# First batches' rows ahead of bulk loads and constants, and new instruction orders, in a gated mLSTM, head attention and expert mixture kernel

**Trace summary.** The page is one execution under the profiler, slowest core; times in us unless marked ns, Lnnn a source line. Parts: engine busy times, 40 slices in busy tenths (PEclk is TensorE's granted clock), DMA queues, the critical chain, the costliest instruction groups (busy, mean ns, idle before and its releaser), DMA issues.

```text
span 398.2 us, 8522 instructions
## 1 busy us (share of the span) xinstructions
PE 318.1 (80%) x3230; PEld 259.3 (65%) x3244; DVE 279.7 (70%) x667; ACT 118.5 (30%) x254; POOL 124.0 (31%) x197
## 2 busy tenths in 40 slices
PE   0573896766874899889979998999899688795976
PEld 0442663655673688678858886887688566573764
DVE  6548626548545877897788879778977877574555
ACT  1165442742232341134132423322341223120110
POOL 4395714176904500450242036004501340100100
PEclk9995776858886999999999999999999989989889
DMA  4941831293259039625923493368149124903000
GB/s 127 288 133 25 241 57 37 79 81 57 26 141 77 29 52 138 54 59 127 82 57 48 124 74 81 29 143 46 54 73 130 14 40 123 77 30 54 0 28 26
DMA packets 138345, 31.43 MB, mean 79 GB/s; under 512 B 120497, under 2 KB 136113, under 8 KB 138305
## 3 DMA queue, kind: packets, MB, share of 16 engines
q1 hardware_dynamic: 137808, 30.76, 48.8%
q10 hardware_dynamic: 496, 0.13, 0.1%
HBM read 20.05 MB, written 10.49 MB: 77 GB/s over the span
## 4 chain that ended last, share of the span: by engine, by line
PE 51%; DVE 16%; ACT 9%; DMA 8%; POOL 6%; issue 5%; SPq 3%; another core or an unknown queue 1%; DVEq 0%; POOLq 0%; ACTq 0%
PE bank_o L1331 7%; PE w L1187 7%; PE bank_x L1168 5%; PE bank_x L1170 4%; PE bank_x L1169 4%; PE w L1176 4%; PE bank_m L1318 3%; PE w L1348 3%; PE w L1168 3%; DMA o_dram<-work 2%; PE w L1169 2%; PE w L1170 2%; DVE fbs L885 2%; DMA q_grp<-q_dram 2%; DMA x_all<-in_x 2%
## 5 line engine op out<-in xcount | busy, mean ns | idle before, releaser
L1148 DVE SCALAR_TENSOR_TENSOR work<-bank_x,gate,work 128x256 f32<-128x256 f32 x128 | 61.6, 481 | 18.1 <-PE bank_x L1170 14.7
L1168 PE MATMUL bank_x<-we_hi,h_hi 128*128 128x512 f32 x128 | 54.7, 428 | 3.1 <-DVE work L1148 3.1
L1170 PE MATMUL bank_x<-we_hi,h_lo 128*128 128x512 f32 x128 | 51.6, 403 | 0.0
L1169 PE MATMUL bank_x<-we_lo,h_hi 128*128 128x512 f32 x128 | 51.2, 400 | 0.0
L657 POOL TENSOR_TENSOR off<-off,wg_b 128x264 f32<-128x264 f32 x8 | 5.7, 708 | 124.8 <-ACT hm L831 124.8
L1331 PEld LDWEIGHTS bank_o<-vals,cell 128*128 128x128 f32 x256 | 33.2, 206 | 2.6 <-DVE cell L1059 0.9
L1331 PE MATMUL bank_o<-vals,cell 128*128 128x33 f32 x256 | 32.7, 285 | 1.3 <-DVE cell L1059 0.7
L1168 PEld LDWEIGHTS bank_x<-we_hi,h_hi 128*128 128x128 f32 x128 | 24.6, 193 | 12.2 <-DVE work L1148 5.1
L1187 PE MATMUL w<-kv_all,q_grp 128*32 128x128 f16 (+1 forms) x768 | 24.9, 295 | 7.6 <-DMA q_grp<-q_dram 5.5
L1170 PEld LDWEIGHTS bank_x<-we_hi,h_lo 128*128 128x128 f32 x128 | 24.5, 192 | 5.6
L1187 PEld LDWEIGHTS w<-kv_all,q_grp 128*32 128x32 f16 (+1 forms) x768 | 20.9, 112 | 10.9 <-DMA q_grp<-q_dram 6.1
(11 more groups left out here) (244 smaller groups left out, 779.9 us busy)
## 6 DMA issues: line engine op xcount, KB each, us to landing
kv_dram<-kv_nat SPq DMA_DIRECT2D x8, 512.0 KB, 3.7
kv_all<-kv_dram SPq DMA_DIRECT2D x64, 64.0 KB, 4.4
vals<-in_ctx SPq DMA_DIRECT2D x16, 128.0 KB, 3.8
we_raw<-in_L_ffn_We SPq DMA_DIRECT2D x2, 1024.0 KB, 7.8
work<-in_x SPq DMA_DIRECT2D x8, 256.0 KB, 2.8
q_dram<-q_nat SPq DMA_DIRECT2D x8, 256.0 KB, 3.2
q_grp<-q_dram SPq DMA_DIRECT2D x8, 256.0 KB, 6.3
o_dram<-work SPq DMA_DIRECT2D x32, 64.0 KB, 4.2
```

Source lines behind the costliest of these rows:

```text
L1148: dve.scalar_tensor_tensor(out=acc[:, j, :], in0=bank_x[k % 2][:, u * D:(u + 1) * D], scalar=gate[:, j, ex:ex + 1], in1=(base if ex == 0 e ...
L1168: pe.matmul(dst, a_hi, b_hi, start=start, stop=False, skip_group_check=True)
L1169: pe.matmul(dst, a_hi, b_lo, start=False, stop=False, skip_group_check=True)
L1170: return pe.matmul(dst, a_lo, b_hi, start=False, stop=stop, skip_group_check=True)
```

**Starting point.**

| measure | value |
|---|---|
| median of 3 runs | 399.65 us |
| profiled execution | 400.13 us |
| its span | 398.2 us |
| TensorE busy | 318.1 us (80%) |
| VectorE busy | 279.7 us (70%) |
| ScalarE busy | 118.5 us (30%) |
| GpSimd busy | 124.0 us (31%) |
| mean granted clock of TensorE | 0.914 |

**Task.**

```python
# x, ctx: (8, 256, 256) fp32; g_xattn, g_ffn scalars
x = x + tanh(g_xattn[0]) * xattn(layernorm(x), ctx, ctx, ...)   # mLSTM cell, 8 heads of 32
x = x + tanh(g_ffn[0]) * ffn(layernorm(x), ...)

# mLSTM cell, per batch
ig = (concat(q, k, v) @ igate_w.T + igate_b).T
fg = (concat(q, k, v) @ fgate_w.T + fgate_b).T
cs = cumsum(log_sigmoid(fg), axis=1)
log_D = where(tril, cs[:, :, None] - cs[:, None, :], -inf) + ig[:, None, :]
m = max(log_D, axis=-1)                          # the row maxima
C = einsum('hsd,htd->hst', qh, kh) / sqrt(DH) * exp(log_D - m)
normalizer = maximum(abs(C.sum(-1)), exp(-m))
h = layernorm(einsum('hst,htd->hsd', C / (normalizer + EPS), vh)) * ln_scale

# ffn
h = rmsnorm(x, gamma1)
q = h @ Wq + bq;  k, v = split((h @ Wdown + bdown) @ Wup + bup)   # 16 heads of 16
att = softmax(einsum('bthd,btgd->bthg', q, k) / 4)                # across heads, per token
x = x + einsum('bthg,btgd->bthd', att, v) @ Wo + bo
h2 = rmsnorm(x, gamma2);  gate = softmax(h2 @ Wg + bg)            # 8 experts
return x + einsum('btd,edf,bte->btf', h2, We, gate)
```

**Change tried.** SyncE loads both first x blocks before their contexts, then the second pair, and the third and fourth pair only after the first gate rows; weights follow the first decay operands. The constants of `m_rows` are set with two selects at the start, and the other constants follow the second normalisation. VectorE splits the maxima right after the scans, and the clearing of `kv_all` and `pt` is a piece of its own (`zero`). Every HEAD and ORDER is another list; GpSimd waits for the end of its own results for one more batch.

```diff
-PE_ORDER = [("X3", 4), ("oT", 3), ("X4", 4), ("past", 1), ("wo", 3), ("pv1", 1), ("X5", 4), ("X6", 4), ("X7", 4),
-            ("h2T", 3), ("sc_a", 2), ("sc_b", 2), ("gate", 3), ("arg0", 0), ("pt_a", 2), ("state", 0), ("lgT", 3),
-            ("qk0", 0), ("pt_b", 2), ("val_a", 2), ("val_b", 2), ("X0", 3), ("hT", 1), ("X1", 3), ("arg1", 0),
-            ("down", 1), ("q", 1), ("kv", 1), ("pv0", 0), ("X2", 3), ("qk1", 0)]
+PE_ORDER = [("kv", 2), ("X2", 4), ("pv0", 1), ("X3", 4), ("oT", 3), ("qk1", 1), ("past", 1), ("X4", 4), ("wo", 3),
+            ("pv1", 1), ("X5", 4), ("X6", 4), ("X7", 4), ("h2T", 3), ("sc_a", 2), ("sc_b", 2), ("gate", 3), ("X0", 3),
+            ("pt_a", 2), ("arg0", 0), ("lgT", 3), ("pt_b", 2), ("val_a", 2), ("val_b", 2), ("hT", 1), ("X1", 3),
+            ("state", 0), ("qk0", 0), ("down", 1), ("q", 1), ("arg1", 0)]
-PE_HEAD = [("gw", 0), ("xT", 0), ("ctxT", 0), ("ctxT", 1), ("gates", 0), ("ctxT", 2), ("xT", 1), ("ctxT", 3),
-           ("gates", 1), ("xT", 2), ("rowT", 0), ("gates", 2), ("arg0", 0), ("state", 0), ("qk0", 0), ("xT", 3),
...
+PE_HEAD = [("ctxT", 0), ("gw", 0), ("xT", 0), ("gates", 0), ("ctxT", 1), ("rowT", 0), ("ctxT", 2), ("xT", 1),
+           ("arg0", 0), ("gates", 1), ("state", 0), ("qk0", 0), ("ctxT", 3), ("arg1", 0), ("pv0", 0), ("xT", 2),
...
-DVE_HEAD = [("start", 0), ("stat", 0), ("xn", 0), ("stat", 1), ("xn", 1), ("stat", 2), ("row_abs", 0), ("stat", 3),
-            ("row_scan", 0), ("xn", 2), ("row_m", 0), ("bias", 0), ("xn", 3), ("score0", 0), ("mask", 0),
...
+DVE_HEAD = [("start", 0), ("stat", 0), ("xn", 0), ("stat", 1), ("xn", 1), ("row_abs", 0), ("row_scan", 0),
+            ("row_m", 0), ("stat", 2), ("zero", 0), ("xn", 2), ("stat", 3), ("mask", 0), ("score0", 0), ("bias", 0),
...
-SP_HEAD = [("start", 0), ("gates", 0), ("weights", 0), ("rows0", 0), ("we", 0), ("vals", 0), ("bias", 0), ("x", 0),
-           ("rows", 0), ("vals", 1), ("gates", 1)]
+SP_HEAD = [("start", 0), ("gates", 0), ("pairs", 0), ("rows0", 0), ("weights", 0), ("vals", 0), ("we", 0), ("x", 0),
+           ("bias", 0), ("vals", 1), ("rows", 0), ("x", 1), ("gates", 1)]
...
                 for b in range(2):
                     sp.dma_start(x_all[:, b], tok(x[b])).then_inc(xin[b], 16)
+                for b in range(2):
                     sp.dma_start(c_all[:, b], tok(ctx_in[b])).then_inc(cin[b], 16)
+                load_pairs(1, 2)
                 sp.wait_ge(consts, 1)
                 load_vals(0)
-                for i in range(1, B // 2):
+
+            def load_pairs(first, last):
+
+                for i in range(first, last):
...
                 made(pool.memset(m_rows[:, :, :], 0.0))
+                made(pool.memset(minus_one[:, :], -1.0))
+                pool.wait_ge(const_chain, n)
+                made(pool.affine_select(out=m_rows[0:SLOPE, :, :],
+                                        in_=minus_one[0:SLOPE, :].unsqueeze(2).to_broadcast([SLOPE, NH, S]),
+                                        compare_op=ALU.is_ge, fill=0.0, base=0, pattern=[[-3, NH], [0, S]],
+                                        channel_multiplier=1))
+                pool.wait_ge(const_chain, n)
+                made(pool.affine_select(out=m_rows[0:SLOPE, :, :], in_=m_rows[0:SLOPE, :, :],
+                                        compare_op=ALU.is_ge, fill=0.0, base=2, pattern=[[3, NH], [0, S]],
+                                        channel_multiplier=-1))
 
             def more_consts():
 
+                pool.wait_ge(p_xn, 2)
...
-                for k in range(3):
-                    pool.wait_ge(const_chain, n)
-                    made(pool.affine_select(out=m_rows[0:SLOPE, :, :], in_=m_rows[0:SLOPE, :, :],
-                                            compare_op=ALU.not_equal, fill=-1.0, base=-k,
-                                            pattern=[[-3, NH], [0, S]], channel_multiplier=1))
...
-                    half = NG * T8 * 4 * H // 2
-                    dve.memset(kv_all[:, 0:half].bitcast(mybir.dt.uint32), 0).then_inc(grp_zeroed, 1)
+                if piece == "zero" and b == 0:
+                    dve.memset(kv_all[:, 0:KV_HALF].bitcast(mybir.dt.uint32), 0).then_inc(grp_zeroed, 1)
+                if piece == "zero" and b == 1:
+                    dve.memset(kv_all[:, KV_HALF:].bitcast(mybir.dt.uint32), 0).then_inc(kv_zeroed, 1)
+                    dve.memset(pt_hi[:, :, :], 0.0)
+                    dve.memset(pt_lo[:, :, :], 0.0).then_inc(pt_zeroed, 1)
```

More of the change, by code:

```diff
@@ L30 @@
-PE_TAIL = []
[L31 to L40, removed]
@@ L41 @@
-ACT_TAIL = []
[L42 to L46, removed]
@@ L47 @@
-DVE_HEAD = [("start", 0), ("stat", 0), ("xn", 0), ("stat", 1), ("xn", 1), ("stat", 2), ("row_abs", 0), ("stat", 3),
-            ("row_scan", 0), ("xn", 2), ("row_m", 0), ("bias", 0), ("xn", 3), ("score0", 0), ("mask", 0),
-            ("score1", 0), ("cell", 0), ("x1", 0), ("norm", 0), ("score0", 1), ("mask", 1), ("row_abs", 1),
-            ("hT_lo", 0), ("dt_lo", 0), ("q_lo", 0), ("kv_lo", 0), ("row_scan", 1), ("score1", 1), ("row_m", 1)]
-DVE_TAIL = []
-POOL_ORDER = [("off", 1), ("rms", 3), ("rs_a", 1), ("keys", 0), ("en", 0), ("rs_b", 1), ("y", 1)]
@@ new lines @@
+PE_HEAD = [("ctxT", 0), ("gw", 0), ("xT", 0), ("gates", 0), ("ctxT", 1), ("rowT", 0), ("ctxT", 2), ("xT", 1),
[3 rows of a table added]
+           ("past", 1), ("pv1", 1), ("rowT", 1)]
+PE_TAIL = []
+ACT_ORDER = [("kv_hi", 2), ("pv_out0", 1), ("oT_hi", 3), ("past_out", 1), ("pv_out1", 1), ("h2", 3), ("h2_hi", 3),
+             ("lg_t", 3), ("soft_a", 2), ("soft_b", 2), ("pt_hi_a", 2), ("exp0", 0), ("pt_hi_b", 2), ("hT_hi", 1),
+             ("lg_exp", 3), ("dt_hi", 1), ("q_hi", 1), ("exp1", 0)]
+ACT_HEAD = [("gw", 0), ("x_out", 0), ("ctx_out", 0), ("gates_out", 0), ("tanh", 0), ("row_exp", 0), ("row_wg", 0),
+            ("ctx_out", 1), ("x_out", 1), ("ctx_out", 2), ("row_out", 0), ("exp0", 0), ("exp1", 0), ("pv_out0", 0),
+            ("past_out", 0), ("pv_out1", 0), ("ctx_out", 3), ("x_out", 2), ("weights", 0), ("exp0", 1),
+            ("gates_out", 1), ("hT_hi", 0), ("x_out", 3), ("dt_hi", 0), ("q_hi", 0), ("exp1", 1), ("gates_out", 2),
+            ("gates_out", 3), ("kv_hi", 0), ("pv_out0", 1), ("we_hi", 0), ("past_out", 1), ("row_exp", 1),
+            ("pv_out1", 1), ("row_wg", 1), ("row_out", 1), ("soft_a", 0), ("soft_b", 0), ("pt_hi_a", 0), ("exp0", 2),
+            ("pt_hi_b", 0), ("we_hi", 1)]
@@ new lines @@
+ACT_TAIL = []
+DVE_ORDER = [("E2", 4), ("oT_lo", 3), ("score1", 1), ("E3", 4), ("E4", 4), ("x2", 3), ("base", 3), ("E5", 4),
+             ("E6", 4), ("cell", 1), ("h2_lo", 3), ("x1", 1), ("max_a", 2), ("max_b", 2), ("E7", 4), ("norm", 1),
+             ("pt_lo_a", 2), ("sum_a", 2), ("pt_lo_b", 2), ("sum_b", 2), ("o_a", 2), ("o_b", 2), ("lg_max", 3),
+             ("hT_lo", 1), ("mask", 0), ("gate", 3), ("score0", 0), ("dt_lo", 1), ("E0", 3), ("q_lo", 1), ("E1", 3),
+             ("kv_lo", 1)]
@@ new lines @@
+DVE_HEAD = [("start", 0), ("stat", 0), ("xn", 0), ("stat", 1), ("xn", 1), ("row_abs", 0), ("row_scan", 0),
+            ("row_m", 0), ("stat", 2), ("zero", 0), ("xn", 2), ("stat", 3), ("mask", 0), ("score0", 0), ("bias", 0),
+            ("score1", 0), ("zero", 1), ("cell", 0), ("x1", 0), ("norm", 0), ("xn", 3), ("hT_lo", 0), ("mask", 1),
+            ("score0", 1), ("dt_lo", 0), ("q_lo", 0), ("kv_lo", 0), ("score1", 1), ("row_abs", 1), ("row_scan", 1),
+            ("row_m", 1)]
+DVE_TAIL = []
@@ L57 @@
+POOL_ORDER = [("rs_b", 2), ("y", 2), ("off", 1), ("rms", 3), ("rs_a", 1), ("en", 0), ("keys", 0)]
+POOL_HEAD = [("start", 0), ("rstd", 0), ("rstd", 1), ("consts", 0), ("row_a", 0), ("rstd", 2), ("en", 0), ("keys", 0),
+             ("rstd", 3), ("off", 0), ("rs_a", 0), ("en", 1), ("keys", 1), ("rs_b", 0), ("w_lo", 0), ("y", 0),
+             ("we_lo", 0), ("off", 1), ("rs_a", 1), ("en", 2), ("row_a", 1), ("keys", 2), ("rs_b", 1), ("y", 1),
+             ("we_lo", 1)]
 POOL_TAIL = []
-SP_ORDER = [("qkv", 2), ("rows", 1), ("vals", 0), ("x", 0), ("out", 4), ("o", 2)]
@@ L59 @@
-SP_HEAD = [("start", 0), ("gates", 0), ("weights", 0), ("rows0", 0), ("we", 0), ("vals", 0), ("bias", 0), ("x", 0),
-           ("rows", 0), ("vals", 1), ("gates", 1)]
+SP_ORDER = [("o", 3), ("qkv", 2), ("vals", 0), ("rows", 1), ("x", 0), ("out", 4)]
+SP_HEAD = [("start", 0), ("gates", 0), ("pairs", 0), ("rows0", 0), ("weights", 0), ("vals", 0), ("we", 0), ("x", 0),
+           ("bias", 0), ("vals", 1), ("rows", 0), ("x", 1), ("gates", 1)]
 SP_TAIL = []
@@ L106, in build @@
     NX = NJ * E // EC
+    KV_HALF = NG * T8 * 4 * H // 2
     QSCALE = float(DH) ** -0.5
@@ L129, in build @@
         minus_half = sb("minus_half", [P, 4])
+        minus_one = sb("minus_one", [P, NH], BF16)
         zero_col = sb("zero_col", [P, 1])
@@ L476, in run @@
                     start()
+                if piece == "pairs":
+                    load_pairs(2, B // 2)
                 if piece == "gates":
@@ L650, in run @@
```

(8 more changed lines are left out.)

**Predicted.** The prediction took TensorE to bound the steady part and one first-batch chain the first 40 us; savings of 5 to 7 us there, counted as 6.5 us in all with nothing for the steady order, gave 393.0 us, range 387.0 to 399.0.

**After the run.** The kernel now needs 4.6% more time.

The kernel after takes 418.38 us (417.31 to 419.6, four runs), against 399.57 us for the kernel before beside it: a ratio of 1.0458, with a 95% interval of 1.0399 to 1.0516. Its profiled execution took 417.31 us, with a span of 415.4 us, 17.2 us more than before.

What follows compares the result with a forecast made beforehand.

Steps and rivals of the forecast that it cites:

- an earlier first batch should be kept to the end: Whole periods follow the first batch, so its gain should last to the end, minus waits for weights that load later.
- one chain: In the first 40 us, one chain for the first batch, from x load through gate rows to maxima, sets the end.
- The sum of 5 to 7 us for the first batch: In the first 40 us, the savings on the first batch's chain were to add up to 5 to 7 us.
- Both x blocks loaded first, and the second pair's contexts out of the way of the first gates: At the start: x ahead of contexts saves 0.7 us; second pair's context transposes and eviction moved away save 1 to 2 us.
- Maxima split at once: After the row scans: splitting the row maxima without first normalising the third pair saves 2.3 us, plus small gaps.
- Weight copies out of the way of the exponential: On ScalarE: weight copies ahead of the first decay exponential move behind the first cells, saving about 1 us.
- VectorE's clear: In the first 40 us: VectorE's 3.47 us clear leaves this stretch, but was only partly on the chain.
- Late weights: Waits for weights that now load later were to reduce the first batch's gain; no separate size was given.
- The stated way to the other side: In the steady part: the new order adds a 1 us wait per period, 8 us over eight periods, giving about 401 us.
- TensorE bounds the steady part: In the steady part: TensorE, busy 37.33 of 40 us, is the bound and leaves little to win.

**Why the prediction was wrong.**

**The outcome and its cause.** The forecast was 393 us from an earlier first batch; measured were 418.38 us for 399.57, 4.6% slower. The main cause is the new HEAD lists, each engine's order of pieces in the fill: with only these put back (and with them the places of the clears and of the bulk loads), and the new steady orders, first loads and constants kept, the kernel took 398.56 us (ratio 0.9973, interval 0.9932 to 1.0014). What they do first of all is make the second group's gate rows, which batches 2 to 7 need, late: the group's first row operation moved from 68.48 to 90.14 us. TensorE's list has that group's transposes ahead of the first batch's scores, and the third batch's decay matmul ahead of the rest of the first batch's softmax, so the scores went from 89.87 to 102.81, that matmul from 92.80 to 114.61, and the load of the first batch's attention output from 110.50 to 127.67, which is the 17.2 us by which the span grew. With this group's pieces put as early among the first batch's as before, on every engine, and the loads of the second batch's decay operands kept ahead of its gate loads on SyncE, the kernel took 407.67 us, so some 11 of the 18.8 us came with these pieces; the rest is lost in the first batch's own steps.

**The step that failed** is "an earlier first batch should be kept to the end": the first batch was expected 5 to 7 us earlier, and every later batch with it. It took one chain as the only one. The first stage prepares two groups, and moving one ahead on in-order lists moves the other back. With the second group's work on GpSimd alone put earlier (the a rows' split ahead, half of the expert weights' split last) the time fell to 410.14 us. When the first batch's keys and values were then also stored earlier, but the second group's rows thereby delayed by 9.8 us, it rose to 415.79 us.

**The sum of 5 to 7 us for the first batch** was too large even at its own point. The first decay matmul came 2.84 us earlier (39.86 for 42.70), its exponential 3.48 us (40.72 for 44.20).
- Both x blocks loaded first, and the second pair's contexts out of the way of the first gates (0.7 and 1 to 2 us): nothing. The contexts, now behind both x blocks, became the load that TensorE waits for first (13.48 us), and the eviction of the first gates began 0.7 us late, at 23.02 for 22.31.
- Maxima split at once (2.3 us): from that eviction to the loads of the maxima were 12.75 us for 14.51, 1.8 us less, so that they left at 35.77 for 36.82. The split itself, now beside GpSimd's split of the a rows, took 2.84 us (32.90 to 35.74) for 1.80 (34.99 to 36.79).
- Weight copies out of the way of the exponential (about 1 us): nothing, as they were not in it. In the kernel before they end at 41.86, ahead of the decay matmul at 42.70, and ScalarE then idles 2.34 us until the first exponential at 44.20. From decay matmul to exponential were 1.50 us before and 0.86 after, with matmuls of 0.39 for 0.61 us.
- What was not in the sum: before, the third pair's gate matmuls stood between the rows and the decay matmul on TensorE. Now the second pair's gates come behind it, and from the loads of the maxima to the decay matmul are 4.09 us for 5.88, 1.8 us less.

The lines of the kernel before on which the last two rest:

```profile
39.09 1.97 PE L1226 MATMUL w<-qt_all,gw_t 128*64 128x256 f32 x8 [1.46 <-ACT qt_all L746]
40.82 1.95 PE L1226 MATMUL w<-ct_all,gw_t 128*64 128x256 f32 x8
...
40.87 0.99 ACT L788 ACTIVATE wu_hi<-q_nat 128x256 fp32r<-128x256 f32 x2
44.20 0.60 ACT L824 ACTIVATE decay<-bank_m 128x512 f32<-128x512 f32 x1 [2.34 <-remote]
```

Then the gain was given back. On VectorE the clear of 3.47 us from 38.62, a normalising and statistics stood ahead of the first cell product, which came only 0.7 us earlier (45.83 for 46.54); a second clear of 3.47 us stood ahead of the cell's division, which was already 0.6 us late (59.23 for 58.63). The prediction had VectorE's clear leave this stretch.

**Late weights** were named as a deduction without a price. Their low parts were done at 73.09 us, and the first `down` (the first batch's down projection) went from 70.13 to 76.08 us; but by 73.09 TensorE was in pieces that its list has ahead of `down`, from the fourth pair's transposes at 71.58 on, so the weights were not its last wait. Moving them brought nothing: with the second group early the kernel took 407.67 us, with the weights early as well 408.35 us.

**The stated way to the other side**, a wait of 1 us in each period of the steady order, was the wrong one. From the load of the first attention output to the end are 287.7 us before and after. That TensorE bounds the steady part held: 36.34 of 40 us busy now, 37.33 before.

The last 7 to 8 us (407.67 with the second group early, against 399.57, or against 400.50 beside it) return with the old HEAD lists only. They arise ahead of the store of the first batch's keys and values, which left at 83.81 us with the second group early and at 75.39 with the old HEAD lists; which pieces cost them stays open.

**What to carry to other kernels.**

With a list per engine, a piece moved ahead moves every piece behind it, on each engine; before pricing what comes earlier, follow the piece that was passed to its first reader, and look what stands behind that reader in its list. A mark that every batch passes (here the load of the first attention output) shows in one subtraction whether a loss lies ahead of it. An engine busy 30% of the time can hold the end: two pieces moved on GpSimd were worth 8.2 us.

**What the runs showed of the hardware.**

A row operation of VectorE with both inputs in SBUF took 4.64 us instead of 0.42. It started at 90.14, just behind GpSimd's 4.51 us subtraction of the expert weights (89.98 to 94.49), and ended at 94.78; with that subtraction moved to the end of GpSimd's list it took 0.42 us. The profile shows all of this as VectorE being busy, so no list of waits names it. The Trainium skill's page "SBUF — State Buffer", section "Who interferes with whom", says that a VectorE instruction with two SBUF inputs contends with a GpSimd instruction that reads SBUF, and that the later one is blocked until the first ends; this trace agrees, with 4.64 against 0.42 us.
